# A mixture of experts that computes every expert, against one that computes only the chosen ones

**Profile.** One profiled execution on the slowest core, in us unless ns is written; L12 is line 12 of the kernel. 1 busy time (PEld: TensorE's weight loads), 2 busy tenths in 40 slices (PEclk: granted clock), 3 DMA queues, 4 the chain that ended last, 5 costly groups with the idle time before them and its releaser, 6 DMA issues.

```text
span 2916.5 us, 51446 instructions
## 1 busy us (share of the span) xinstructions
PE 2648.1 (91%) x21914; PEld 1541.1 (53%) x21914; DVE 1678.2 (58%) x3574; ACT 1257.1 (43%) x2062; POOL 140.9 (5%) x116
## 2 busy tenths in 40 slices
PE   5998889999999898999999989999998998899987
PEld 2555355555564544555555454565656463455554
DVE  3337774646547576464554748646555666856443
ACT  3353445444443534544435252544444434354421
POOL 0000110100000101010000010100000010101000
PEclk9989899989989988989999999898999998999986
DMA  5001000001000100000100010000010001000000
GB/s 192 2 1 63 7 2 10 1 15 62 11 5 1 69 1 10 1 7 10 63 14 1 1 69 1 10 2 10 10 63 10 1 1 66 2 1 1 1 4 4
DMA packets 16708, 58.78 MB, mean 20 GB/s; under 512 B 9568, under 2 KB 9696, under 8 KB 15072
## 3 DMA queue, kind: packets, MB, share of 16 engines
q1 hardware_dynamic: 16336, 53.27, 5.0%
q10 hardware_dynamic: 144, 2.22, 0.2%
HBM read 53.38 MB, written 2.10 MB: 19 GB/s over the span
## 4 chain that ended last, share of the span: by engine, by line
PE 79%; DVE 11%; ACT 7%; issue 2%; POOL 0%; DVEq 0%; ACTq 0%; POOLq 0%
PE psum L2386 12%; PE psum L2397 6%; PE psum L2205 4%; PE psum L217 3%; PE psum L2199 3%; PE psum L211 3%; PE psum L1463 3%; PE psum L1450 3%; PE psum L506 2%; PE psum L528 2%; PE psum L1418 2%; PE psum L489 2%; PE psum L479 2%; DVE tmp L2446 2%; PE psum L881 2%
## 5 line engine op out<-in xcount | busy, mean ns | idle before, releaser
L2386 PE MATMUL psum<-h,moe_weights 128*128 128x512 f32 x768 | 362.5, 609 | 19.9 <-DVE tmp L2446 16.3
L2386 PEld LDWEIGHTS psum<-h,moe_weights 128*128 128x128 f32 x768 | 139.2, 193 | 178.6 <-issue 134.5
L2352 DVE SCALAR_TENSOR_TENSOR tmp<-psum,tmp 128x128 f32<-128x128 f32 x448 | 125.4, 344 | 156.0 <-PE psum L2397 139.1
L2397 PEld LDWEIGHTS psum<-moe_weights,tmp 128*128 128x128 f32 x1536 | 180.6, 193 | 29.2 <-issue 16.6
L2397 PE MATMUL psum<-moe_weights,tmp 128*128 128x128 f32 x1536 | 186.4, 278 | 7.7 <-DVE tmp L2446 7.4
L2446 DVE TENSOR_TENSOR tmp<-tmp,psum 128x1536 f32<-128x1536 f32 x64 | 112.3, 1755 | 86.3 <-PE psum L2386 86.3
L2205 PE MATMUL psum<-tmp,consts 128*128 128x512 f32 x256 | 145.1, 652 | 17.9 <-DVE tmp L2323 17.4
L2319 DVE TENSOR_TENSOR_SCAN tmp<-tmp 128x512 f32<-128x512 f32 x128 | 156.4, 1222 | 3.2
L240 ACT ACTIVATE tmp<-psum 128x512 f32<-128x512 f32 x104 | 61.5, 595 | 206.0 <-PE psum L211 205.8
L182 ACT ACT_TABLE_LOAD x105 | 134.7, 1283 | 20.3 <-PEq L2915 18.5
L217 PE MATMUL psum<-tmp,consts 128*128 128x512 f32 x208 | 119.2, 663 | 24.5 <-ACT tmp L240 24.5
(11 more groups left out here) (369 smaller groups left out, 4979.7 us busy)
## 6 DMA issues: line engine op xcount, KB each, us to landing
moe_weights<-moe_d SPq DMA_DIRECT2D x4, 4612.0 KB, 13.4
moe_weights<-moe_d SPq DMA_DIRECT2D x4, 4120.0 KB, 13.5
weights<-weights_d SPq DMA_DIRECT2D x1, 2243.0 KB, 18.2
weights<-weights_d ACTq DMA_DIRECT2D x1, 2164.0 KB, 11.9
tmp<-x_t SPq DMA_DIRECT2D x8, 256.0 KB, 2.8
c<-ctx_t SPq DMA_DIRECT2D x8, 256.0 KB, 3.2
ctok<-ctx_tok SPq DMA_DIRECT2D x8, 256.0 KB, 6.7
fill<-mask SPq DMA_DIRECT2D x32, 64.0 KB, 2.7
```

The costliest lines, as they stand in the source:

```text
L2386: mm = eng.matmul(k.psum[s][c][:], k.weight("l2f_w1" if name == "u" else "l2f_w3")[:, at:at + 128], k.b("h", s), start=True, stop=True)
L2397: mm = eng.matmul(k.psum[s][3][:, t * 128:(t + 1) * 128], k.b(f"t{9 + c}", s)[:, t * 128:(t + 1) * 128], k.weight("l2f_w2")[:, at:at + 128 ...
```

**Starting point.**

- time, median of 3 runs (range): 2921.54 us (2909.16 to 2921.64)
- profiled execution, its time and its span: 2918.34 us, 2916.5 us
- mean granted clock of PE: 0.923
- busy, share of the span: PE: 2648.1 us, 91%
- DVE: 1678.2 us, 58%
- ACT: 1257.1 us, 43%
- POOL: 140.9 us, 5%
- chain of work that ended last: PE, DVE, ACT, issue: 79%, 11%, 7%, 2%

**Task.**

```python
def _L2_ffn_ref(x, gate_w, w1, w3, w2):
    xf = x.reshape(-1, x.shape[-1])
    scores = jax.nn.softmax(xf @ gate_w.T, axis=-1)
    expert_weights, expert_indices = jax.lax.top_k(scores, K)          # K = 2
    expert_weights = expert_weights / jnp.sum(expert_weights, axis=-1, keepdims=True)
    x_rep = jnp.repeat(xf, K, axis=0)
    flat_idx = expert_indices.reshape(-1)
    for e in range(E):                                                 # E = 8
        m = (flat_idx == e)[:, None]
        xe = jnp.where(m, x_rep, 0.0)
        h = jax.nn.silu(xe @ w1[e].T) * (xe @ w3[e].T)
        y = y + jnp.where(m, h @ w2[e].T, 0.0)
    y = jnp.sum(y.reshape(T, K, -1) * expert_weights[..., None], axis=1)
...
x = x + _L2_ffn_ref(_layernorm(x, axis=-1), L2_ffn_gate_w, L2_ffn_w1, L2_ffn_w3, L2_ffn_w2)
```

**Patch.** Stage `L2Ffn` now counts how many of the 1,024 choices (512 tokens, two each) go to each expert, gives each expert as many tiles of 128 rows as it needs, and so each choice a row; 15 tiles are enough for any routing. Eight indirect DMAs of POOL, each of 128 rows, write the tokens to their rows in DRAM, one DMA brings the 15 tiles back to SBUF, and PE transposes them. The tiles are computed in five groups of three. The weights of a tile's expert are fetched for that tile, each of the three matrices by a DMA of SP whose address is read from SBUF: nine DMAs of 192 KB a group, into one buffer for each matrix and stream. The results go to DRAM by group, eight indirect DMAs gather each token's two rows, and DVE weighs and adds them. Only the weights of `L0Ffn` are still loaded into the shared buffer as a whole, once in a turn. The order of the two streams in `RUNS` is new for every engine. At the start POOL clears the rows in DRAM.

```diff
...
+    N, GROUPS, EACH, HID, PARTS = 15, 5, 3, 384, ("w1", "w3", "w2")
...
+        self.dve = self.steps("l2f_dve", [*Norm.DVE, *Gate.DVE[:-1], "two", "three", "four", "more", "tiles", "upto", "base",
+                                          "over1", "over2", "over3", "line", "row", "row0", "row1", "pick", "at_row",
+                                          "past", "expert", "at_expert", "wsum", "wrecip", "weights", "xt1", "xt3"]
+                              + [f"hid{q}" for q in n] + ["y0", "y1", "sum", "x"])
...
+    def pe_product(self, eng, name, q):
+        k, u, s = self.k, self, self.s
+        if name == "w3":
+            eng.wait_ge(u.act.sem, u.act.at(f"silu{q}"))
+        elif q:
+            eng.wait_ge(u.dve.sem, u.dve.at(f"hid{q - 1}"))
+        else:
+            eng.wait_ge(u.act.sem, u.act.at("xt2"))
+            eng.wait_ge(u.dve.sem, u.dve.at("xt1"))
+        eng.wait_ge(k.expert_in[s][name], 48 * (self.group(q) + 1))
+        for j in range(self.EACH):
+            for c in range(3):
+                mm = eng.matmul(k.psum[s][c][:, j * 128:(j + 1) * 128],
+                                k.expert[s][name][:, j * 384 + c * 128:j * 384 + (c + 1) * 128],
+                                self.turned(self.EACH * q + j), start=True, stop=True)
+        mm.then_inc(u.pe.sem, u.pe.one(f"{name}{q}"))
+
+    def pe_down(self, eng, q):
+        k, u, s = self.k, self, self.s
+        eng.wait_ge(u.dve.sem, u.dve.at(f"hid{q}"))
+        if q:
+            eng.wait_ge(u.act.sem, u.act.at(f"y{q - 1}"))
+        eng.wait_ge(k.expert_in[s]["w2"], 48 * (self.group(q) + 1))
+        for j in range(self.EACH):
+            for c in range(3):
+                mm = eng.matmul(k.psum[s][3][:, j * 128:(j + 1) * 128],
+                                self.hidden()[:, c * 384 + j * 128:c * 384 + (j + 1) * 128],
+                                k.expert[s]["w2"][:, j * 384 + c * 128:j * 384 + (c + 1) * 128], start=c == 0, stop=c == 2)
+        mm.then_inc(u.pe.sem, u.pe.one(f"w2{q}"))
+
+    def pe_program(self, eng):
+        k, u, s = self.k, self, self.s
+        yield from self.norm.pe(eng)
+        yield
+        yield from self.gate.pe(eng)
         for t in range(NT):
-            for c in range(self.TILES):
-                at = (e * self.TILES + c) * 128
-                mm = eng.matmul(k.psum[s][3][:, t * 128:(t + 1) * 128], k.b(f"t{9 + c}", s)[:, t * 128:(t + 1) * 128],
-                                k.weight("l2f_w2")[:, at:at + 128], start=c == 0, stop=c == self.TILES - 1)
-        mm.then_inc(u.pe.sem, u.pe.one(f"d{e}"))
-
-    def pe_program(self, eng):
-        k, u, s = self.k, self, self.s
-        yield from self.norm.pe(eng)
-        yield
-        eng.wait_ge(k.moe_in[1], 16 * (self.turn + 1))
-        yield from self.gate.pe(eng)
-        yield
-        for e in range(8):
-            self.pe_product(eng, "u", e)
-            yield
-            if e:
-                self.pe_down(eng, e - 1)
-            yield
-            self.pe_product(eng, "v", e)
-            yield
-        self.pe_down(eng, 7)
-        yield
-        eng.wait_ge(u.dve.sem, u.dve.at("acc7"))
+            mm = eng.transpose(k.psum[s][0][:, t * 128:(t + 1) * 128], k.b("h", s)[:, t * 128:(t + 1) * 128], k.const("ident"))
+        mm.then_inc(u.pe.sem, u.pe.one("htok"))
+        yield
+        g = self.gate.g
+        eng.wait_ge(u.dve.sem, u.dve.at("four"))
+        bank = k.psum[s][3]
+        eng.matmul(bank[:, 64:96], k.const("before"), g(7), start=True, stop=False)
+        eng.matmul(bank[:, 72:80], k.const("ones"), g(7)[:, 0:8], start=False, stop=False)
+        eng.matmul(bank[:, 80:96], k.const("ones"), g(9)[:, 0:16], start=False, stop=True)
+        eng.matmul(bank[:, 96:104], k.const("ones"), g(9)[:, 16:24], start=True, stop=True)\
+           .then_inc(u.pe.sem, u.pe.one("rank"))
+        yield
+        eng.wait_ge(k.sorted_in[s], 16 * (self.turn + 1))
+        for j in range(4):
+            if j == 0:
+                eng.wait_ge(u.act.sem, u.act.at("htok"))
+            if j == 3:
+                eng.wait_ge(u.dve.sem, u.dve.at("line"))
+            n = min(4, self.N - 4 * j)
+            for i in range(n):
+                mm = eng.transpose(k.psum[s][j][:, i * 128:(i + 1) * 128], self.sorted()[:, (4 * j + i) * 128:(4 * j + i + 1) * 128],
+                                   k.const("ident"))
+            mm.then_inc(u.pe.sem, u.pe.one(f"xt{j}"))
+            yield
+        for q in range(self.GROUPS):
+            self.pe_product(eng, "w1", q)
+            yield
+            if q:
+                if q == 1:
+                    eng.wait_ge(u.dve.sem, u.dve.at("xt3"))
+                self.pe_down(eng, q - 1)
+            yield
+            self.pe_product(eng, "w3", q)
+            yield
+        self.pe_down(eng, self.GROUPS - 1)
+        yield
+        eng.wait_ge(u.dve.sem, u.dve.at("sum"))
         for t in range(NT):
-            mm = eng.transpose(k.psum[s][0][:, t * 128:(t + 1) * 128], k.b("t5", s)[:, t * 128:(t + 1) * 128],
+            mm = eng.transpose(k.psum[s][0][:, t * 128:(t + 1) * 128], k.b("t7", s)[:, t * 128:(t + 1) * 128],
                                k.const("ident"))
         mm.then_inc(u.pe.sem, u.pe.one("back"))
         yield
 
...
+        for j in (0, 2):
+            eng.wait_ge(u.pe.sem, u.pe.at(f"xt{j}"))
+            eng.copy(self.turned(4 * j, 4), k.psum[s][j][:]).then_inc(u.act.sem, u.act.one(f"xt{j}"))
+            yield
+        for q in range(self.GROUPS):
+            if q:
+                if q == 1:
+                    eng.wait_ge(u.pe.sem, u.pe.at("xt3"))
+                self.act_results(eng, q - 1)
+                yield
+            eng.wait_ge(u.pe.sem, u.pe.at(f"w1{q}"))
+            if q:
+                eng.wait_ge(u.dve.sem, u.dve.at(f"hid{q - 1}"))
+            eng.activation(self.gated(), self.products(), ACT.Silu).then_inc(u.act.sem, u.act.one(f"silu{q}"))
             log_and_exp_table(eng)
             yield
-        yield
-
-    def dve_hidden(self, eng, e):
-        k, u, s = self.k, self, self.s
-        eng.wait_ge(u.pe.sem, u.pe.at(f"v{e}"))
-        eng.wait_ge(u.act.sem, u.act.at(f"silu{e}"))
-        if e:
-            eng.wait_ge(u.pe.sem, u.pe.at(f"d{e - 1}"))
-        eng.tensor_tensor(k.wide(s, 9, 3), k.wide(s, 6, 3), self.products(), ALU.mult)\
-           .then_inc(u.dve.sem, u.dve.one(f"hid{e}"))
+        self.act_results(eng, self.GROUPS - 1)
...
+    def dve_hidden(self, eng, q):
+        k, u, s = self.k, self, self.s
+        eng.wait_ge(u.pe.sem, u.pe.at(f"w3{q}"))
+        eng.wait_ge(u.act.sem, u.act.at(f"silu{q}"))
+        if q:
+            eng.wait_ge(u.pe.sem, u.pe.at(f"w2{q - 1}"))
+        eng.tensor_tensor(self.hidden().rearrange("p (c n) -> p c n", n=self.HID), self.gated(), self.products(), ALU.mult)\
+           .then_inc(u.dve.sem, u.dve.one(f"hid{q}"))
+
+    def dve_counts(self, eng):
+
+        u, g = self, self.gate.g
+        upto = lambda n: g(9)[:, n * 8:(n + 1) * 8]
+        both = lambda t: g(7)[:, t * 8:(t + 1) * 8]
+        eng.wait_ge(u.dve.sem, u.dve.at("gboth"))
+        eng.tensor_tensor(upto(0), both(0), both(1), ALU.add).then_inc(u.dve.sem, u.dve.one("two"))
+        yield
+        eng.wait_ge(u.dve.sem, u.dve.at("two"))
+        eng.tensor_tensor(upto(1), upto(0), both(2), ALU.add).then_inc(u.dve.sem, u.dve.one("three"))
+        yield
+        eng.wait_ge(u.dve.sem, u.dve.at("three"))
+        eng.tensor_tensor(upto(2), upto(1), both(3), ALU.add).then_inc(u.dve.sem, u.dve.one("four"))
+        yield
+
+    def dve_rows(self, eng):
+
+        k, u, s, g, t8 = self.k, self, self.s, self.gate.g, self.gate.t8
+        more = g(10).rearrange("p (e j) -> p e j", j=4)
...
+        eng.wait_ge(u.dve.sem, u.dve.at("base"))
+        eng.scalar_tensor_tensor(t8(13), self.rank().rearrange("p (t e) -> p t e", e=8), float(self.N),
+                                 base.unsqueeze(1).broadcast_to([128, NT, 8]), ALU.mult, ALU.add)\
+           .then_inc(u.dve.sem, u.dve.one("line"))
+        yield
+        eng.wait_ge(u.dve.sem, u.dve.at("line"))
+        eng.scalar_tensor_tensor(g(13), g(12), 1.0 - 128 * self.N, g(13), ALU.mult, ALU.add)\
+           .then_inc(u.dve.sem, u.dve.one("row"))
+        yield
+        eng.wait_ge(u.dve.sem, u.dve.at("row"))
+        eng.tensor_tensor(g(14), g(13), g(3), ALU.mult).then_inc(u.dve.sem, u.dve.one("row0"))
+        eng.tensor_tensor(g(15), g(13), g(6), ALU.mult).then_inc(u.dve.sem, u.dve.one("row1"))
+        yield
+        eng.wait_ge(u.dve.sem, u.dve.at("row1"))
+        eng.tensor_reduce(self.at()[:, 0:8], k.b("t15", s)[:, 14 * 32:16 * 32].rearrange("p (t e) -> p t e", e=8), AX.X, ALU.add)\
+           .then_inc(u.dve.sem, u.dve.one("pick"))
+        yield
+        eng.wait_ge(u.dve.sem, u.dve.at("pick"))
+        eng.tensor_copy(k.at_row[s][:], self.at()[:, 0:8]).then_inc(u.dve.sem, u.dve.one("at_row"))
+        yield
...
+        for j in (1, 3):
```

(182 more changed lines are left out.)

157 lines of the change are left out of this document (75 added, 82 removed).

**Predicted.** PE, busy for 91% of the span, was taken to bound the kernel. From 2921 us, 227 us of PE work came off and 80 us of uncovered latency was added: about 2770 us, range 2660 to 2930 us.

**Effect.** Change in run time: +2.6%.

The changed kernel took 2989.61 us (median of 4 runs, 2983.39 to 2996.68) against 2915.35 us before: ratio 1.0265, 95% interval 1.0235 to 1.0294, so 74 us slower. The profiled execution took 2984.2 us with a span of 2982.4 us, at a mean granted clock of PE of 0.870 (0.923 before).

The account below looks back on a forecast made before the run.

Parts of the forecast that it names:

- The work taken away: In L2Ffn, fewer expert matmuls, less 19 more transposes, take 28 us a stage off PE, about 227 us in all.
- DVE and ACT not the bound: DVE and ACT lose work too, from 64 instructions of 1,536 columns each to 40 of 1,152, but do not bound the kernel.
- The weight loads hidden: Nine weight loads of a group cost SP about 5.7 us, below the group's own chain of roughly 8 us, so mostly hidden.
- About 40 us of latency in each stage: In each L2Ffn stage, both trips through DRAM with the counting add about 40 us to the stage's own stream.
- the other side: Slower case, chance 0.19: indirect DMAs take some 4 us, PE stands before the transposes, 35 us more lost a stage, about 3050 us.
- The other stream fills most of that on PE; if a quarter is lost, that is 80 us.: Of the about 40 us a stage for trips and counting, the other stream's PE work covers most; 80 us is lost overall.
- Nothing else added but latency: Besides 19 more transposes, at most 4.2 us a stage, the change adds only latency in each stage's own stream.
- The clock was taken as given: PE's matmuls were priced from measured rows, 0.223 us per 128 columns, with no term for a changed clock.

**Why the prediction was wrong.**

It was forecast that the time would fall by 151 us to 2770 us; it rose by 74 us to 2990 us.

In what follows "the four stretches" are the parts of the run, one in each turn, that hold the two streams' expert stages: 1,005 us before and 1,068 us after.

- **The work taken away** (forecast 227 us of PE, counted in full). Right in size: by busy time and granted clock PE's work in the four stretches fell by about 216 us. But it doesn't count in full. With the expert work cut by 262 us in the old kernel and nothing added, the time fell by 204 us (ratio 0.9300), 78% of it. In the changed kernel two thirds of the products left out, 160 us, took only 43 us off.
- **DVE and ACT not the bound.** Right for their busy time, which fell (DVE from 1678 to 1598 us). As links of a chain they matter more. PE is idle for 77 us ahead of the first and second products (19.9 us before), 55 us of it until silu is done. The rows below show why.
- **The weight loads hidden.** Right in the order of the change: with four fifths of them gone the kernel took 2981 us, ratio 1.0257 against 1.0265. The size behind it was too small: nine loads were to keep SP for 5.7 us, less than a group's chain of about 8 us, and nine in a row took 9.8 us, as SP reads each address from SBUF first. PE waited 11 us for them in the whole run.
- **About 40 us of latency in each stage.** Right: 17.6 us on the way to the experts and 14.2 us on the way back, besides counting and transposes. The forecast of the other side (an indirect DMA of 4 us, 3050 us in all) had this wrong: one takes POOL about 1 us.
- **"The other stream fills most of that on PE; if a quarter is lost, that is 80 us."** This is the step that failed. The added latency cost about twice that. With an order of the two streams made for each kernel by the same search, the changed kernel took 2987 us (ratio 1.0229) and the one without its trips through DRAM 2819 us (0.9663): the trips cost 165 us, give or take 20, or 21 us in each stage of the 32 us that they take, two thirds rather than a quarter. They turn a change that would gain 3.4% into one that loses 2.3%. In the order of the change taking them out gave only 31 us.
- **Nothing else added but latency.** A term was missing. Without the trips the new stage is at 0.9663, and the old kernel with nothing but its work cut at 0.9300: 106 us for the rest (counting, 15 more transposes of tokens and four more before the sort, loads by tile, results copied by ACT, five groups in place of eight experts), where the sum had 34 us, for the transposes. The two kernels differ in their order too; a new order gave the old kernel 9 us.
- **The clock was taken as given.** The prediction priced PE's work by rows at nearly the full clock. In the four stretches the clock fell from 0.94 to about 0.80, which cost about 116 us, more than half of what the work gave. It comes with the idle time: with two thirds of the products left out and the stretches 4 to 7% shorter, it fell further, to 0.64 to 0.72.

So the terms, in ratios at 2,915 us: -204 us for the work, +106 us for the rest of the stage and +165 us for the trips give the +67 us of the changed kernel in its new order (they do so by construction, each being the step from one kernel to the next), and its own order is 10 us worse. The forecast had -262, +34 and +80 us. The miss of about 225 us is thus 85 us for the trips, 72 us for the rest of the stage, 58 us for work that didn't count in full, and 10 us for the order.

**The main cause** is thus latency that the second stream doesn't cover. The two streams together have PE work for about 675 us (at full clock) of the 1,068 us; PE idles for 223 us (60 us before), and its lower clock takes another 171 us (54 us before). The trips through DRAM are the largest part of it: 165 us between two kernels that have and don't have them. That a stream's longer chain leaves the other with too few products ready to fill it is the reading of this; the runs show the cost and not each step of it.

A second part lies on ACT. Its timeline in the changed kernel, and that of ACT and PE in the kernel before (start, us, engine, line, what, in brackets the idle time before and what ended it):

```profile
528.22 0.48 ACT L2493 COPY tmp<-psum 128x384 f32<-128x384 f32 x1 [6.76 <-PE psum L2436]
528.71 1.28 ACT L2516 ACT_TABLE_LOAD   x1
530.00 1.13 ACT L2516 ACTIVATE tmp<-psum 128x1152 f32<-128x1152 f32 x1
...
541.47 1.28 ACT L2435 ACT_TABLE_LOAD   x1
542.76 1.45 ACT L2435 ACTIVATE tmp<-psum 128x1536 f32<-128x1536 f32 x1
...
541.41 2.84 PE L2397 MATMUL psum<-moe_weights,tmp 128*128 128x128 f32 x24
544.27 2.84 PE L2386 MATMUL psum<-h,moe_weights 128*128 128x512 f32 x6
```

In both kernels silu waits for its own product and for the multiplication of the group or expert before. In the kernel before it (L2435) waits for nothing else, and PE does the third product of the expert before (L2397) meanwhile. In the changed kernel ACT has a new step ahead of silu, the copy of the results of the group before (L2493), which waits for that third product (L2436). So silu starts only when the third product is done, and copy, table load and silu (2.9 us) come behind it instead of beside it. ACT stood 183 us before these copies and only 7 us before silu for silu's own product. No run moved the copy behind silu, so how much of the 106 us it holds isn't shown; it is also in every kernel that was derived from the changed one.

What the trace of the changed kernel shows of PE's clock (PE's timeline, read in the same way):

```profile
519.36 2.27 PE L2423 MATMUL psum<-tmp,moe_weights 128*128 128x128 f32 x18 [2.07 <-ACT tmp L2516]
521.97 2.00 PE L1946 MATMUL psum<-tmp,l2a_out 64*128 64x256 f32 x16 [0.33 <-DVE tmp L2055]
523.89 2.28 PE L2423 MATMUL psum<-tmp,moe_weights 128*128 128x128 f32 x18
526.00 2.17 PE L2436 MATMUL psum<-moe_weights,tmp 128*128 128x128 f32 x18
528.01 1.02 PE L212 MATMUL psum<-x,consts 128*128 128x512 f32 x2
531.19 3.86 PE L2423 MATMUL psum<-tmp,moe_weights 128*128 128x128 f32 x18 [2.15 <-ACT tmp L2516]
```

The same 18 instructions take 2.27 and 2.28 us and then 3.86 us, nearly at 1.2 instead of 2.4 GHz, behind idle gaps of 2.07, 0.33 and 2.15 us. "TensorE: Matmul & The Clock Gate" of the Trainium skill (What's actually happening) says that the throttled clock is the default and activity releases it. By that rule waits cost PE time twice, and the trace agrees: the clock is 0.76 to 0.83 in the four stretches of the changed kernel, in which PE is idle for 19 to 22% of the time, against 0.94 with 6% before.

**What stays open.** The 165 us are a difference of two orders, each the best that one search found. The search counted on 134 us less for the changed kernel and got 10 us, so a better order may exist and would make the trips cheaper; another search may move the number. In the order of the change the trips' removal gave 31 us, and removing nearly everything gave 70 us: those runs price a part in an order made for something else. The order of the change isn't shown to be at fault, as the new one gives the full kernel the same time within the intervals. Of the 106 us the parts weren't told apart. That the weight loads are hidden was tested in the order of the change alone; in the faster kernel without trips PE waits 8.7 us for them. The trips weren't put back into the order in which the kernel without them took 2819 us.

**What to carry to other kernels.**

Where two interleaved streams keep PE busy by filling each other's waits (91% here), work taken from PE counts for the most part as long as both chains keep their length (78% of it here), and latency put into a chain counts too, here by two thirds. So price both: the busy time at the clock that the new idle share will leave, and the longer chain. Look also at what a new step on another engine waits for, and what stands behind it there. Leaving a part out in a fixed order can say little of its worth (31 us in the order of the change, 165 us between two orders made anew): give each variant an order of its own, by one rule, with the old kernel as control.

**What the runs showed of the hardware.**

- Leaving out work can lower the clock enough to take much of it back: with two thirds of the products gone the mean clock of the run fell from 0.870 to 0.835 (profiled runs), and PE's busy time in the first two of the four stretches fell by 44 us, where 80 us of products (at full clock) were left out.
- Eight indirect DMAs of 128 rows each keep POOL for 10.0 and 10.5 us (two cases in the trace of the changed kernel), and the last lands 2.6 to 3.0 us after POOL took it up; the load of 960 KB that needs them takes 4.6 us more.
- A load whose address SP reads from SBUF takes SP about 1.1 us (nine in 9.8 us), of which the issue itself is 0.33 us.
